# Mixture of experts: the second product from high and low parts too, relu in place in PSUM, GpSimd's instructions unrolled

**Profiler page.** One profiled execution on the slowest core, in us unless ns is written; L12 is line 12 of the kernel. 1 busy time (PEld: TensorE's weight loads), 2 busy tenths in 40 slices (PEclk: granted clock), 3 DMA queues, 4 the chain that ended last, 5 costly groups with the idle time before them and its releaser, 6 DMA issues. The chain is left out here.

```text
span 3634.5 us, 52564 instructions
## 1 busy us (share of the span) xinstructions
PE 2960.3 (81%) x19328; PEld 2134.0 (59%) x19328; DVE 1926.1 (53%) x3708; ACT 1338.8 (37%) x2331; POOL 1348.5 (37%) x1238
## 2 busy tenths in 40 slices
PE   2999898899889998499996116988888869499998
PEld 1454444444444444388785115868686858487876
DVE  1466777777777766232232886474747445222332
ACT  1565555555555554022221114343434324222221
POOL 1645555555555541333342440202020206433433
PEclk9999999999999998699998558999999989699999
DMA  8400000000111100233432334141414059534332
GB/s 281 136 19 30 30 30 30 30 30 30 30 30 36 47 25 22 92 124 137 151 123 72 133 121 137 40 144 36 147 37 148 12 175 303 181 106 140 126 130 90
DMA packets 225220, 339.81 MB, mean 93 GB/s; under 512 B 37368, under 2 KB 133754, under 8 KB 223473
## 3 DMA queue, kind: packets, MB, share of 16 engines
q1 hardware_dynamic: 187856, 248.75, 21.6%
q10 hardware_dynamic: 20768, 42.21, 3.6%
q0 software_dynamic: 16384, 45.99, 3.5%
HBM read 206.70 MB, written 134.82 MB: 94 GB/s over the span
## 5 line engine op out<-in xcount | busy, mean ns | idle before, releaser
L690 ACT ACTIVATE a_e<-a_ps 128x512 f32<-128x512 f32 x640 | 330.2, 603 | 335.8 <-PE a_ps L480 335.5
L1073 PE MATMUL e_ps<-e_w,e_hT 128*128 128x256 f32 x2048 | 450.8, 381 | 1.6 <-ACT e_hT L1091 1.6
L908 DVE TENSOR_TENSOR a_weight<-a_ps,keep 128x512 int32<-128x512 int32 x640 | 396.8, 684 | 84.9 <-PE a_ps L505 84.9
L1073 PEld LDWEIGHTS e_ps<-e_w,e_hT 128*128 128x128 f32 x2048 | 388.9, 191 | 55.0 <-ACT e_hT L1091 2.4
L1091 ACT ACTIVATE e_hT<-e_ps,e_b 128x512 f32<-128x512 f32 x256 | 176.5, 690 | 593.5 <-PE e_ps L1061 593.5
L1061 PE MATMUL e_ps<-e_rowsT,e_w_halves 128*128 128x512 f32 x1536 | 365.4, 397 | 9.9 <-POOL e_w_halves L1007 9.9
L380 POOL TENSOR_SCALAR a_e<-a_e 128x2048 f32<-128x2048 f32 x160 | 305.9, 1912 | 134.3 <-ACT a_e L690 124.9
L684 ACT ACTIVATE a_weight<-a_weight 128x2048 f32<-128x2048 f32 x160 | 305.4, 1908 | 113.0 <-DVE a_weight L908 113.0
L1061 PEld LDWEIGHTS e_ps<-e_rowsT,e_w_halves 128*128 128x128 f32 x1536 | 291.9, 190 | 72.2 <-issue 10.7
L1103 DVE TENSOR_TENSOR e_rowsT<-e_ps,e_rowsT 128x512 fp32r<-128x512 f32 x64 | 41.3, 687 | 468.8 <-ACT e_rowsT L1084 468.8
L1406 POOL TENSOR_TENSOR s_tbd<-s_qv,head_of 128x2048 f32<-128x2048 f32 x8 | 30.8, 3874 | 551.6 <-ACT s_qv L1634 551.6
(11 more groups left out here) (231 smaller groups left out, 5550.8 us busy)
## 6 DMA issues: line engine op xcount, KB each, us to landing
e_w<-in_w SPq DMA_DIRECT2D x64, 1024.0 KB, 9.1
rows<-a_blank ACTq DMA_DIRECT2D x2, 16512.0 KB, 89.4
e_rows<-rows SPq DMA_DIRECT2D x32, 1032.0 KB, 5.3
s_hb<-hT SPq DMA_DIRECT2D x64, 512.0 KB, 4.0
yT<-s_yts SPq DMA_DIRECT2D x64, 256.0 KB, 2.0
o_yT<-yT SPq DMA_DIRECT2D x16, 1024.0 KB, 7.3
a_x<-in_x SPq DMA_DIRECT2D x16, 512.0 KB, 3.9
a_xres<-in_x SPq DMA_DIRECT2D x16, 512.0 KB, 4.7
```

What stands on the lines that cost most here:

```text
L690: act.activation(e_ring[:, G % E_RING, r, :], ps[:, unit_no["E", n, g, r] % BANKS, :], ACT.Exp, scale=0.25).then_inc(exp_done, 1)
L908: dve.tensor_tensor(w_ring[:, G % W_RING, r, :].bitcast(I32), ps[:, unit_no["W", n, g, r] % BANKS, :].bitcast(I32), keep[:, KEEP[g % 5], : ...
L1073: last = pe.matmul(ps[:, 6 + t % 2, 0:D], hT[:, u, j, t * P:(t + 1) * P], w2_sb[:, u, j, :], start=(j == 0), stop=(j == HC - 1))
```

**Starting point.**

- time, median of 3: 3633.61 us (3629.24 to 3637.93)
- profiled execution, its own time: 3636.26 us
- its span in the profile: 3634.5 us
- mean granted TensorE clock: 0.912
- TensorE matmuls busy: 2960.3 us (81%)
- VectorE busy: 1926.1 us (53%)
- GpSimd busy: 1348.5 us (37%)
- ScalarE busy: 1338.8 us (37%)
- second product (line 1073), both stages: 450.8 us busy, 2048 passes
- first product (line 1061), both stages: 365.4 us busy, 1536 passes

**Reference program.**

```python
def _L0_ffn_ref(x, Wg, bg, W1, b1, W2, b2):
    ...
    buf = jnp.zeros((n_exp, cap, d), x.dtype).at[idx, safe_pos].add(jnp.where(keep[:, None], xf, 0.0))
    h = jax.nn.relu(jnp.einsum('ecd,edh->ech', buf, W1) + b1[:, None, :])
    y = jnp.einsum('ech,ehd->ecd', h, W2) + b2[:, None, :]
    out = y[idx, safe_pos] * gate[:, None]
    out = jnp.where(keep[:, None], out, 0.0)
    return out.reshape(x.shape)
...
x = x + _L0_attn_a_ref(...)
x = x + _L0_ffn_ref(...)
x = x + _L0_attn_b_ref(...)
x = x + _L0_ffn_ref(...)
```

**Modification.** The second product is formed as the first: hT and w2 are each held as a high and a low float32r part, and three products are summed. ScalarE applies relu in place in the PSUM bank and then copies it to the high part of hT; VectorE subtracts for the low part. hT has one buffer for each part instead of two whole ones. GpSimd makes the two parts of w2 as well, into one buffer, and its instructions for the 16 experts are written out instead of looped over.

```diff
--- before.py
+++ after.py
@@ -951,7 +951,8 @@
         rows = sb("rows", [P, 2, TILES, ROW])
         rowsT = sb("rowsT", [P, 2, 2, DC, CAP], F32R)
         w1_halves = sb("w1_halves", [P, 2, 2, DC, HID], F32R)
-        hT = sb("hT", [P, 2, HC, CAP])
+        w2_halves = sb("w2_halves", [P, 2, HC, D], F32R)
+        hT = sb("hT", [P, 2, HC, CAP], F32R)
         y = sb("y", [P, 2, TILES, D])
         out = sb("out", [P, 2, TILES, D])
         spare = sb("spare", [P, 1])
@@ -964,6 +965,9 @@
         w1_step = sem("w1_step")
         h_full = sem("h_full")
         h_ready = sem("h_ready")
+        h_high = sem("h_high")
+        h_low = sem("h_low")
+        w2_step = sem("w2_step")
         y_full = sem("y_full")
         y_ready = sem("y_ready")
         out_ready = sem("out_ready")
@@ -996,9 +1000,11 @@
 
         @block.gpsimd
         def _(pool):
-            def split(e, u, n):
-
-                pool.wait_ge(loaded[u], START + 16 * LOADS * n)
+            def split_first(e):
+                u = e % 2
+                pool.wait_ge(loaded[u], START + 16 * LOADS * (e // 2 + 1))
+                if e >= 2:
+                    pool.wait_ge(h_full, START + HC * (e - 1))
                 apart(pool, c)
                 whole = w1_sb[:, u].rearrange("p c h -> p (c h)")
                 high, low = (w1_halves[:, u, half].rearrange("p c h -> p (c h)") for half in range(2))
@@ -1006,6 +1012,15 @@
                 pool.wait_ge(w1_step, START + 2 * e + 1)
                 pool.tensor_tensor(low, whole, high, ALU.subtract).then_inc(w1_step, 1)
 
+            def split_second(e):
+                if e:
+                    pool.wait_ge(y_full, START + TILES * e)
+                whole = w2_sb[:, e % 2].rearrange("p j d -> p (j d)")
+                high, low = (w2_halves[:, half].rearrange("p j d -> p (j d)") for half in range(2))
+                pool.tensor_copy(high, whole).then_inc(w2_step, 1)
+                pool.wait_ge(w2_step, START + 2 * e + 1)
+                pool.tensor_tensor(low, whole, high, ALU.subtract).then_inc(w2_step, 1)
+
             def scatter(e, u):
                 pool.wait_ge(number_ready, START + e + 1)
                 pool.wait_ge(out_ready, START + TILES * (e + 1))
@@ -1016,15 +1031,15 @@
                                             out[:, u, t, :], None,
                                             bounds_check=NTOK - 1, oob_is_err=False).then_inc(out_stored[u], 16)
 
-            for u in range(2):
-                split(u, u, 1)
-            with pool.Fori(0, EXPERTS // 2 - 1) as i:
-                for u in range(2):
-                    pool.wait_ge(h_full, START + HC * (2 * i + u + 1))
-                    split(2 * i + u + 2, u, i + 2)
-                    scatter(2 * i + u, u)
-            for u in range(2):
-                scatter(EXPERTS - 2 + u, u)
+            split_first(0)
+            split_second(0)
+            split_first(1)
+            for e in range(EXPERTS):
+                if e + 2 < EXPERTS:
+                    split_first(e + 2)
+                if e + 1 < EXPERTS:
+                    split_second(e + 1)
+                scatter(e, e % 2)
             for u in range(2):
                 pool.wait_ge(out_stored[u], 16 * TILES * EXPERTS // 2)
 
@@ -1052,10 +1067,7 @@
                 pe.wait_ge(rowsT_low, START + 2 * e + 2)
                 pe.wait_ge(w1_step, START + 2 * e + 2)
                 for j in range(HC):
-                    if j < 4:
-                        pe.wait_ge(h_ready, START + HC * e)
-                    else:
-                        pe.wait_ge(h_ready, START + HC * e + j - 3)
+                    pe.wait_ge(h_low, START + HC * e + max(j - 3, 0))
                     terms = [(a, b, k) for a, b in ((0, 0), (0, 1), (1, 0)) for k in range(DC)]
                     for a, b, k in terms:
                         last = pe.matmul(ps[:, 2 + j % 4, :], w1_halves[:, u, a, k, j * P:(j + 1) * P],
@@ -1063,15 +1075,18 @@
                     last.then_inc(h_full, 1)
                 if more:
                     turn_rows(e + 1, 1 - u, n + u)
-                pe.wait_ge(h_ready, START + HC * (e + 1))
+                pe.wait_ge(w2_step, START + 2 * e + 2)
                 for t in range(TILES):
                     if t < 2:
                         pe.wait_ge(y_ready, START + TILES * e)
                     else:
                         pe.wait_ge(y_ready, START + TILES * e + t - 1)
-                    for j in range(HC):
-                        last = pe.matmul(ps[:, 6 + t % 2, 0:D], hT[:, u, j, t * P:(t + 1) * P], w2_sb[:, u, j, :],
-                                         start=(j == 0), stop=(j == HC - 1))
+                    terms = [(0, b, j) for j in range(HC) for b in range(2)] + [(1, 0, j) for j in range(HC)]
+                    for a, b, j in terms:
+                        if t == 0 and b == 0:
+                            pe.wait_ge(h_low if a else h_high, START + HC * e + j + 1)
+                        last = pe.matmul(ps[:, 6 + t % 2, 0:D], hT[:, a, j, t * P:(t + 1) * P], w2_halves[:, b, j, :],
+                                         start=((a, b, j) == terms[0]), stop=((a, b, j) == terms[-1]))
                     last.then_inc(y_full, 1)
 
             experts_in_turn(pe, turn_rows, turn)
@@ -1088,8 +1103,11 @@
                     act.wait_ge(h_full, START + HC * e + j + 1)
                     if j == 0:
                         act.wait_ge(loaded[u], START + 16 * LOADS * n)
-                    act.activation(hT[:, u, j, :], ps[:, 2 + j % 4, :], ACT.Relu, bias=b1_sb[:, u, j:j + 1])\
-                       .then_inc(h_ready, 1)
+                        act.wait_ge(y_full, START + TILES * e)
+                    bank = ps[:, 2 + j % 4, :]
+                    act.activation(bank, bank, ACT.Relu, bias=b1_sb[:, u, j:j + 1]).then_inc(h_ready, 1)
+                    act.wait_ge(h_ready, START + HC * e + j + 1)
+                    act.activation(hT[:, 0, j, :], bank, ACT.Copy).then_inc(h_high, 1)
                 if more:
                     high_rows(e + 1, 1 - u, n + u)
 
@@ -1104,6 +1122,10 @@
                        .then_inc(rowsT_low, 1)
 
             def turn(e, u, n, more):
+                for j in range(HC):
+                    dve.wait_ge(h_high, START + HC * e + j + 1)
+                    dve.tensor_tensor(hT[:, 1, j, :], ps[:, 2 + j % 4, :], hT[:, 0, j, :], ALU.subtract)\
+                       .then_inc(h_low, 1)
                 if more:
                     low_rows(e + 1, 1 - u, n + u)
                 dve.wait_ge(loaded[u], START + 16 * LOADS * n)
```

**After the run.** Run time went up by 8.9%.

| | before | after |
|---|---|---|
| time, median | 3635.77 us (4 runs) | 3958.18 us (3953.29 to 3959.26, 4 runs) |
| ratio | | 1.0886, 95% interval 1.0870 to 1.0901 |
| span in the profile | 3634.5 us | 3951.5 us |
| mean granted TensorE clock | 0.912 | 0.867 |

The kernel is slower by 322 us. On the page of the changed kernel the second product has become cheaper for TensorE (430.0 us busy instead of 450.8, in 3072 passes instead of 2048), but there is a new wait in front of it. Two lines of the page's groups: line, engine, operation, tiles, shapes and count; then busy us and mean ns of one; then the idle time before them and what ended it.

What follows compares the result with a forecast made beforehand. GpSimd's w2 split, behind the load and w1 split, was taken to bound each expert: 25.6 + 11.5 + 2.3 = 39.4 us, 12.1 more than before. Over both stages 329 us more gave 3963 us, range 3895 to 4015.

Steps and rivals of the forecast that it cites:

- w2 ready 25.6 us after the second product's end: GpSimd, each expert: load 12.3, w1 split 6.7, then w2 split 6.6 us, counted from the end of a second product.
- TensorE idle for 12 us an expert: TensorE, done with the first product at 11 and transposes at 13.5 us, waits 12 us for w2.
- A pass of 256 columns at 0.12 us: Second product on TensorE: 96 passes at half of 0.235 us each, so 11.5 us instead of 14.0.
- The low clock costs 2.3 us behind each idle stretch: TensorE after each idle stretch: granted clock 0.50 for 4.8 us, adding 2.3 us to the period.
- ScalarE's and VectorE's work on hT fits: The work added on hT for ScalarE and VectorE fits into the idle time; no time added.
- Fourteen experts in each stage wait, two gain: Each stage: 14 experts lose 12.1 us, first and last save 2.5 each; 164 us a stage, 329 for both.
- The way to end faster: the w2 split does not gate, about 3554 us: Rival: w2 split does not hold TensorE up; each expert takes 12.3 + 1.0 + 11.5 = 24.8 us; faster given 0.02.

**Why the prediction was right.**

The forecast was 3963 us in a range of 3895 to 4015; the measured time was 3958.18 us, against 3635.77 before (ratio 1.0886, 1.0870 to 1.0901).

**The main cause of the loss is the place of the w2 split in GpSimd's order.** The split of w2 for expert e+1, which TensorE needs next, stands behind the split of w1 for expert e+2, whose load is issued only when the second product of expert e has been read. With these two splits swapped and all else of the change kept, the kernel took 3633.29 us, a ratio to the kernel before of 1.0006 (0.9997 to 1.0016): the whole loss was gone. With GpSimd's part of the change alone, and relu, hT and the products as before, it took 4038.02 us (one run), with the same wait of 12.1 us in front of the second product.

**w2 ready 25.6 us after the second product's end.** Right: TensorE started its second product 25.9 us after the end of the one before. The sum was 12.3 for the load, 6.7 for the w1 split and 6.6 for the w2 split, taken from the rows of the w1 split, since both are 2048 elements on 128 partitions. It measured 12.5, then 1.89 + 4.64 and 2.02 + 4.49 us for the operations. The price of a new operation could be read from an old one of the same shape. The prediction let the load go out once the product has left PSUM; in the kernel it waits for the operation behind that, which writes the result from SBUF tensors. That made no difference here, as this operation took its usual 0.48 us, but it does below.

**TensorE idle for 12 us an expert.** Right: 12.2 us, 341.6 in all.

**A pass of 256 columns at 0.12 us.** Right: 96 passes at full clock take 11.77 us, 0.123 each, where 11.5 was estimated. So weight loads did not lengthen the passes enough to bring the kernel over 4000 us. Whether they add the last 0.003 us is not shown: both the passes and the weight loads were busy all through the 8.9 us at full clock. The product fell from 13.98 us by 2.2 and not 2.5.

**The low clock costs 2.3 us behind each idle stretch.** Right in mechanism, and 0.4 us too high in size. The granted clock was 0.50 in the first 5 us of a second product, and the 28 products behind a wait took 13.0 to 14.5 us instead of 11.8, on average 13.7, which is 1.9 more. With TensorE kept busy by added matmuls through the idle time of 7 experts in each stage their products took 11.8 us, and the kernel 3927.12 us, 31 us less: 2.2 us for each of the 14 (2.0 by the profiled spans). The Trainium skill, TensorE: Matmul & The Clock Gate, Part 1 ("What's actually happening"), describes the gate so: "the default state is throttled, and activity releases the throttle". The traces agree: with 12.2 us of idle time in front the clock was at half, with the added matmuls in front it was at 1.00.

**ScalarE's and VectorE's work on hT fits.** Right that it fits, but it fits beside the first product and not in the idle time. Relu and copy take 0.66 + 0.60 us for each of the eight parts of the first product, which itself takes 1.38 us for each (11.07 / 8), no longer than the 11.26 us in all before. In the traced expert the last subtraction for hT ended at 3650.47, 2 us after the first product and 13 us before the second began. So the work on hT would not have needed the idle time, as the kernels with the better order of splits also show.

**Fourteen experts in each stage wait, two gain.** Right: the first and the last second product of each stage have no wait of this kind, and the last took 11.67 us. One expert took 39.5 us, where 39.4 was forecast. It was set against 27.3 us for one undisturbed expert of the kernel before, while the mean there was 27.6, in part because the clock fell once in each stage there too (second products of 15.3 and 15.7 us instead of 13.98). 28 x 11.9 (39.5 - 27.6) less 9 for the other four makes 324 us, against 322 measured and 317 in the spans.

**How near the number came.** That 3963 lies 5 us from the measured time is partly luck. The second product began 0.3 us later than forecast and took 0.3 us more at full clock, the low clock cost 0.4 less, and the period before was 0.3 us an expert (about 8 us in all) longer than the one that was used; these errors largely cancel.

**The way to end faster: the w2 split does not gate, about 3554 us.** Real, but not reached by the swap of the splits alone, which left the kernel at 3633.29 us. Two costs that the sum did not have ate the gain. The w2 split then began in the instant in which VectorE made the last result; beside GpSimd's cast that operation took 1.75 us instead of 0.48, so the next load was issued later. And TensorE's gap grew from 1.5 to 3.0 us, behind which the clock was at 0.50 in the traced expert. With the split held back until that result was written, the kernel took 3568.71 us (ratio to the kernel before 0.9838, 0.9821 to 0.9856), with the operation at 0.48 us and the gap at 1.7. So the change is worth about 59 us in this kernel (against 3627.34 us for the kernel before, in the same set of runs) when GpSimd's order lets it be. Between the kernel with the swap alone and this one lie 2.1 us an expert (27.8 against 25.7). No run of its own divides them, but the trace of the swap alone does so roughly: its six experts whose transposes took 1.09 us, with the clock still up behind gaps of 2.7 to 3.0 us, took 27.0 us each. So about 1.2 us are the late load, and the other 0.9 the clock.

**What to carry to other kernels.**

GpSimd ran its instructions in the order of the program, so a wait in front of one held up all behind it: the w2 split could have begun when the second product ended (3637.51), and began at 3656.55, behind the load and the w1 split. Before giving such an engine a new task, write down at what time in the period each of its inputs arrives and each of its outputs is needed, and put the task whose output is needed first ahead of the one whose input comes last. A gap on TensorE can cost more than its length, when the clock falls in it: 12.2 us of idle time cost 1.9 us more here, and gaps of about 3 us cost 0.9 more on average. An operation of 0.5 us counts too when its end issues the next load. When the engine that the change relieves (here TensorE, by 2.2 us an expert) already waits for a load at the end of its turn, check what issues that load.

**What the runs showed of the hardware.**

- VectorE's operation on two SBUF tensors (128x256, e_y and e_rows) took 1.75 us instead of 0.48 where a cast of GpSimd ran beside it, while its subtractions of an SBUF tensor from PSUM kept their 0.69 us beside GpSimd's subtraction. The Trainium skill, GPSIMD Engine Reference, section 1 (Specifications), lists SBUF interfaces shared with VectorE, with contention for VectorE's instructions "with two SBUF inputs" or in a 2-port mode; the 1.75 us agree.
- VectorE's cast of 4 columns took 0.16 us for the first and the last expert of a stage in the changed kernel and 3.6 to 5.6 us for the others, where it ran beside GpSimd's operations; in the kernel before it took 3.4 to 3.9 there. It cost the changed kernel nothing, but with the splits in the better order the second product waits 0.28 us for the result that is read behind it.
- With the split held back, gaps of 1.5 to 1.9 us before the transposes left the clock up in all 14 gaps of stage e2. With the swap alone the gaps were 2.7 to 3.3 us, and in 11 of 14 the transposes took 1.3 to 1.97 us instead of 1.09. A short gap is no guarantee: in the kernel before, behind a gap of 1.90 us, the transposes took their 1.09 us, but the granted clock was 0.79 over the 8 us around them (3302 to 3310), and the second product took 15.66 us instead of 13.98.
